# Shift rows of the cross-attentions in two groups of eight heads, under a new order table

## The chip, the cores and the metric

The kernel runs on the 8 cores of one Trainium2 chip, one batch element on each core, without any exchange between cores. The time is that of the slowest core, in microseconds (us) on the device.

## The reference

Two layers over x (8, 512, 256) and a context (8, 64, 256), 16 heads of 16. The kernel counts them as three: 0 is the cross-attention with its feed-forward block, 1 the causal self-attention, 2 the second cross-attention with its feed-forward block.

```python
# layer 0: cross-attention over the context, feed-forward
x = x + softmax(q(x) k(ctx)^T / 4) v(ctx) @ Wo + bo
x = x + gelu(x @ W1 + b1) @ W2 + b2
# layer 1: norm, causal self-attention with rope
x = x + attn(rope(q(ln1(x))), rope(k(ln1(x))), v(ln1(x))) @ sa_wo + sa_bo
# layer 2: norm, cross-attention with rope; norm, feed-forward
x = x + attn(rope(q(ln2(x))), rope(k(ctx)), v(ctx)) @ ca_wo + ca_bo
x = x + gelu(ln3(x) @ fc1_w + fc1_b) @ fc2_w + fc2_b
```

Each softmax is taken with a shift: the largest score of a token and head is subtracted before the exponential.

## The kernel before, in words

A core's 512 tokens are two halves h (0, 1) of two tiles i (0, 1) of 128 tokens. All three layers are cut into steps such as `("cpeak", l, h, i, g)`, and each step has parts on engines in a row: TensorE (PE) computes into one of 8 PSUM banks, ScalarE (ACT) or VectorE (DVE) empties it, GpSimd (POOL) takes elementwise work that needs no bank, SP issues the transfers. Every product is made of three, of high and low parts (`wq_hi`, `wq_lo`), so every weight is loaded to one of 4 `stage` buffers (`wload`), rounded on ACT and subtracted on DVE or POOL (`wsplit`).

`Plan` (L466) walks all steps once before the kernel is built, with prices per part (`KINDS`, `OTHERS`, `PE_TIME`, `CONST_TIME`), and picks on each engine the startable step of highest rank: the way left to the end plus `LEAN`, `NUDGE` and `FAVOUR` for the first half. Only the order and the buffers are taken from it. Each engine then runs its list strictly in that order, waiting on semaphores. `LOADS` is the order of the weight and constant loads on SP, `MOVED` says which step runs on which engine, `FILL` how many products of the identity with itself PE runs ahead of a step (they wait for the step's bank and for `ident` alone).

The steps that the change and the prediction speak of, for a cross-attention l (0 or 2) and half h:

- `heads`: queries. `qflip`: turns them into `qstack`, a column per token. In l = 2 a norm (`stats`, `aggr`, `var`, `rstd`, `center`, `norm`), `turn x`, and the rope steps (`sine`, `rope`, `ropeadd`, `hi`, `lo`) stand around `heads`.
- `cpeak` (i, g): scores of tile i against the context for 8 heads (group g); DVE reduces them to `neg_max` (L1630).
- `shift`: PE turns `neg_max` into rows (L1212), ACT copies them to `max_row` (L1388). `maxrow`: SP sends the rows into `qstack` by two transfers, one per parity of the head (L803), so that the next product subtracts them.
- `cscore` (c = 0 to 3, four heads each): the shifted scores, exponential on ACT (L1393). `cweigh` (w = 0, 1): weighted values, `cscore` 2w and 2w + 1, emptied to `out_t` (L1401). `tokens`, `scale`, `turn a`, `rows`: back to tokens, division by the sum, output weights. Then the feed-forward block: `turn f`, `up`, `hid`, `down`, `out`.
- In layer 1 `peak`, `shift`, `score`, `dscore` (masked on POOL, L1817), `weigh` and `weighed` do the same with four groups of heads.

In layer 0 and 2 the whole of a half had one `shift` step:

```python
bank(("shift", l, h, 0), "act", ..., deps=[("cpeak", l, h, i, g) for i in range(TPH) for g in range(2)])
add(("maxrow", l, h, 0), [("shift", l, h, 0)])
for c in range(GROUPS):
    bank(("cscore", l, h, c), "act", deps=[("maxrow", l, h, 0)], ...)
```

## Time and profile before

| | |
|---|---|
| median of 3 runs | 191.51 us (190.95 to 191.55) |
| the profiled execution | 191.73 us, span of its slowest core (core 1) 190.1 us |
| spans of the 8 cores | 187.2 to 190.1 us |
| busy: PE, DVE, ACT, POOL | 95%, 73%, 61%, 39% |
| PE instructions | 1560 |
| chain that ended last | PE 60%, DMA 13%, DVE 11%, ACT 4%, POOL 4% |

A product whose result comes out is counted as busy until then, so matmuls that follow each other overlap: what one costs PE is the distance of their starts, not the mean length in a row. A product of fp32 operands is two PE instructions in the profile, one of the rounded kind is one. Idle time of an engine stands in brackets, with what ended it.

### The profile page before, as it was taken

How to read it: one execution, taken by the hardware profiler on the slowest of the kernel's cores; microseconds unless marked ns; L12 is line 12 of the kernel's file. 1: busy time of each engine (PE TensorE's matmuls, PEld its weight loads, DVE VectorE, ACT ScalarE, POOL GpSimd, SP SyncE). 2: the span in 40 equal slices, each digit the busy share in tenths (PEclk: the TensorE clock that was granted, in tenths of full speed). 3: DMA queues.
4: the chain of work that ended last, by engine and by line, in shares of the span. 5: the costliest groups of instructions: out<-in, count | busy, mean ns of one | idle time of the engine just before them, and what ended most of it. 6: DMA issues, size and time to landing. Idle time of an engine off the chain costs nothing.

```text
span 190.1 us, 4185 instructions; the slowest of 8 cores (187.2 to 190.1 us)
## 1 busy us (share of the span) xinstructions
PE 179.7 (95%) x1560; PEld 156.1 (82%) x1560; DVE 138.0 (73%) x385; ACT 116.6 (61%) x248; POOL 74.8 (39%) x96
## 2 busy tenths in 40 slices
PE   7999998799999999998899999998999999999992
PEld 5889966499999998997777777776987886999992
DVE  5378965597178898999999997715998776586221
ACT  4379458784735459867987569794517548625440
POOL 5329740133873102497177312638613002321340
PEclk9999999999999999999999999999999999999999
DMA  5997593884000010402020000000000000000101
GB/s 118 253 281 183 177 211 113 184 221 186 0 0 3 0 55 0 114 3 103 15 76 33 5 2 3 4 0 3 0 0 7 0 3 3 2 0 3 55 0 55
DMA packets 7501, 11.77 MB, mean 62 GB/s; under 512 B 1493, under 2 KB 2874, under 8 KB 7482
## 3 DMA queue, kind: packets, MB, share of 16 engines
q1 hardware_dynamic: 7482, 11.51, 22.3%
q8 instruction: 12, 0.20, 0.4%
q14 instruction: 7, 0.06, 0.1%
HBM read 10.89 MB, written 0.52 MB: 60 GB/s over the span
## 4 chain that ended last, share of the span: by engine, by line
PE 60%; DMA 13%; DVE 11%; issue 5%; ACT 4%; POOL 4%; SPq 1%; POOLq 0%; DVEq 0%
PE bank L1038 52%; DMA stage<-in_wq 4%; DVE bank L1638 4%; DMA stage<-in_w 3%; PE bank L1171 3%; DMA stage<-in_wo 3%; DMA ctx_sin<-in_ctx_sin 2%; PE bank L1129 2%; DVE neg_max L1630 2%; POOL wo_lo L1733 1%; ACT kstack L1380 1%; PE bank L1212 1%; DMA qstack<-max_row 1%; DVE neg_max L1638 1%; PE bank L1274 1%
## 5 line engine op out<-in xcount | busy, mean ns | idle before, releaser
L1393 ACT ACTIVATE probs<-bank 128x512 f32<-128x512 f32 x56 | 29.2, 604 | 7.6 <-PE bank L1038 7.4
L1638 DVE CUSTOM_DVE_ANT_0 bank<-bank,behind 128x256 f32<-128x256 f32 (+3 forms) x64 | 29.1, 521 | 0.0
L1417 ACT ACTIVATE gelu<-bank,cols 128x256 f32<-128x256 f32 x32 | 15.1, 477 | 22.2 <-PE bank L1038 22.1
L1817 POOL TENSOR_SCALAR_AFFINE_SELECT probs<-probs 128x256 f32<-128x256 f32 (+1 forms) x24 | 11.9, 504 | 23.0 <-ACT probs L1393 22.6
L1810 POOL TENSOR_TENSOR hid_lo<-gelu,hid_hi 128x256 fp32r<-128x256 f32 x13 | 9.8, 752 | 24.8 <-DVE hid_hi L1666 13.1
L1038 PE MATMUL bank<-turned_hi,up_w_hi 128*128 128x256 f32 x64 | 18.5, 289 | 0.2 <-DVE turned_lo L1532 0.2
L1038 PE MATMUL bank<-down_w_hi,hid_hi 128*128 128x256 f32 x64 | 18.2, 285 | 0.0
L1038 PE MATMUL bank<-turned_hi,up_w_lo 128*128 128x256 f32 x64 | 18.1, 283 | 0.0
L1038 PE MATMUL bank<-turned_lo,up_w_hi 128*128 128x256 f32 x64 | 18.1, 282 | 0.0
L1038 PE MATMUL bank<-down_w_hi,hid_lo 128*128 128x256 f32 x64 | 18.0, 282 | 0.0
L1038 PE MATMUL bank<-down_w_lo,hid_hi 128*128 128x256 f32 x64 | 17.9, 280 | 0.0
L1038 PEld LDWEIGHTS bank<-qstack,kstack 128*128 128x128 f32 x96 | 12.3, 189 | 3.6 <-issue 3.2
L1038 PE MATMUL bank<-qstack,kstack 128*128 128x256 f32 (+1 forms) x96 | 14.5, 291 | 0.6 <-ACT kstack L1380 0.5
L1351 ACT ACTIVATE turned_hi<-bank 128x256 fp32r<-128x256 f32 x28 | 10.2, 392 | 7.1 <-PE bank L1129 7.0
L1038 PE MATMUL bank<-ident 128*128 128x128 f32 x102 | 14.5, 278 | 0.0
L1532 DVE TENSOR_TENSOR turned_lo<-bank,turned_hi 128x256 fp32r<-128x256 f32 x28 | 11.2, 416 | 4.1 <-ACT turned_hi L1351 3.9
L1038 PEld LDWEIGHTS bank<-ident 128*128 128x128 f32 x102 | 12.8, 191 | 1.3 <-issue 1.2
L1038 PE MATMUL bank<-kstack,qstack 128*128 128x256 f32 (+3 forms) x64 | 13.5, 341 | 0.3 <-issue 0.3
L1171 PE MATMUL bank<-ident,split 128*128 128x128 f32 x96 | 13.3, 277 | 0.3
L1038 PEld LDWEIGHTS bank<-turned_hi,up_w_hi 128*128 128x128 f32 x64 | 12.2, 190 | 0.6 <-DVE turned_lo L1532 0.6
L1171 PEld LDWEIGHTS bank<-ident,split 128*128 128x128 f32 x96 | 10.7, 141 | 2.1 <-DVE split L1604 0.9
L1672 DVE TENSOR_TENSOR hid_lo<-gelu,hid_hi 128x256 fp32r<-128x256 f32 x19 | 8.4, 443 | 5.5 <-ACT hid_hi L1417 5.1
(163 smaller groups left out, 508.9 us busy)
## 6 DMA issues: line engine op xcount, KB each, us to landing
stage<-in_w SPq DMA_DIRECT2D x16, 256.0 KB, 4.2
rows_bc<-in_rows SPq DMA_DIRECT2D x1, 896.0 KB, 6.7
norm_rows<-in_norm SPq DMA_DIRECT2D x3, 256.0 KB, 4.4
stage<-in_wq SPq DMA_DIRECT2D x2, 256.0 KB, 4.1
stage<-in_x SPq DMA_DIRECT2D x2, 256.0 KB, 4.6
ctx_ck<-in_ck SPq DMA_DIRECT2D x2, 256.0 KB, 4.8
stage<-in_wo SPq DMA_DIRECT2D x2, 256.0 KB, 5.0
stream<-in_x SPq DMA_DIRECT2D x2, 256.0 KB, 4.9
```

The costliest lines, as they stand in the source:

```text
L1038: return nc.tensor.matmul(out, stationary, moving, start=start, stop=stop, **kw)
L1129: last = nc.tensor.transpose(out[:, k * P:(k + 1) * P], src[:, k * P:(k + 1) * P], ident[:])
L1171: last = nc.tensor.transpose(out[:, n * P:(n + 1) * P], src[:, at:at + 2, :, :].rearrange("p h s e -> p (h s e)"), ident[:])
L1351: last = nc.scalar.activation(turned[h][0][:, :, i * P:(i + 1) * P], src[:, 0:D].rearrange("p (k n) -> p k n", k=KT), ACT.Copy)
L1393: last = nc.scalar.activation(probs[u][:], src[:], ACT.Exp, scale=SCALE)
L1417: last = nc.scalar.activation(into[:], src[:, 0:TH], ACT.Gelu_apprx_tanh, bias=col("b11" if l else "b10", c))
L1532: last = nc.vector.tensor_tensor(turned[h][1][:, :, at], src[:, 0:D].rearrange("p (k n) -> p k n", k=KT), turned[h][0][:, :, at].bitcast(F ...
L1630: last = nc.vector.tensor_reduce(neg_max[h][:, i, 8 * g:8 * g + 8], src[:].rearrange("p (a k) -> p a k", a=8), AX.X, ALU.max, negate=True)
L1638: last = nc.vector.tensor_tensor_reduce(scores, scores, behind[:, T - n_keys:], -1.0, 3e38, ALU.add, ALU.min, neg_max[h][:, i, 4 * g + j:4 ...
L1672: last = nc.vector.tensor_tensor(hid[u][1][:], gelu[u][:], hid[u][0][:].bitcast(F32), ALU.subtract)
L1810: last = nc.gpsimd.tensor_tensor(hid[u][1][:], gelu[u][:], hid[u][0][:].bitcast(F32), ALU.subtract)
L1817: last = nc.gpsimd.affine_select(out=t, in_=t, compare_op=ALU.is_ge, fill=0.0, base=0, pattern=[[0, len(entries)], [1, P]], channel_multip ...
```

## The change

1. `shift` and `maxrow` of the cross-attentions have two steps per half, one per group of 8 heads; a group needs the two `cpeak` of its own heads alone. `cscore` 0 and 1 wait for the first group's rows, 2 and 3 for the second's. That makes four `shift` and four `maxrow` steps more, so eight transfers more, of half the size.
2. `var` of the norms moves from POOL to DVE.
3. `cweigh` of layer 2, half 0, is emptied into the key buffer instead of `out_t`.
4. The plan's prices, `LOADS`, `FILL` (51 products become 29), `MOVED`, `FAVOUR`, `LEAN` and `NUDGE` are new, so nearly every list is in another order.

```diff
-    ("cpeak", 0, 1, 0, 1): 4, ("cscore", 0, 1, 0): 3, ("cweigh", 2, 1, 0): 2, ("cweigh", 2, 1, 1): 2,
-    ("heads", 0, 0, 0): 6, ("heads", 2, 1, 1): 4, ("qflip", 1, 0, 1, 0): 4, ("qflip", 1, 1, 1, 0): 4,
-    ("rows", 2, 0, 0): 1, ("shift", 1, 0, 2): 1, ("shift", 2, 0, 0): 3, ("shift", 2, 1, 0): 1,
-    ("turn", "a", 0, 0, 0): 1, ("turn", "a", 2, 0, 1): 1, ("turn", "f", 2, 0, 0): 2, ("turn", "x", 1, 1, 0): 7,
-    ("turn", "x", 2, 1, 0): 5,
+    ("cpeak", 2, 0, 0, 0): 1, ("cscore", 2, 0, 2): 3, ("cscore", 2, 1, 0): 4, ("cscore", 2, 1, 2): 1,
+    ("peak", 0, 2, 0): 1, ("qflip", 1, 0, 0, 0): 1, ("qflip", 1, 1, 0, 0): 3, ("shift", 1, 0, 0): 1,
+    ("shift", 2, 0, 0): 2, ("turn", "x", 1, 1, 0): 9, ("turn", "x", 2, 1, 0): 2, ("up", 2, 0, 0): 1,
...
-FAVOUR = 35.48
+FAVOUR = 242.15
...
-    ("wload", "wq0", 0), ("const", "few_rows"), ("const", "ident"), ("wload", "x0", 0), ("const", "ctx"),
+    ("wload", "wq0", 0), ("wload", "x0", 0), ("const", "few_rows"), ("const", "ident"), ("const", "ck0"),
...
-            bank(("shift", l, h, 0), "act", **{f"max_row{h}": [("dma", ("maxrow", l, h, 0))]}, deps=[("cpeak", l, h, i, g) for i in range(TPH) for g in range(2)])
-            add(("maxrow", l, h, 0), [("shift", l, h, 0)])
+            for g in range(2):
+                bank(("shift", l, h, g), "act", **{f"max_row{h}": [("dma", ("maxrow", l, h, g))]}, deps=[("cpeak", l, h, i, g) for i in range(TPH)])
+                add(("maxrow", l, h, g), [("shift", l, h, g)])
             for c in range(GROUPS):
-                bank(("cscore", l, h, c), "act", deps=[("maxrow", l, h, 0)], follows=("cscore", l, h, c - 1) if c else None,
+                bank(("cscore", l, h, c), "act", deps=[("maxrow", l, h, c // 2)], follows=("cscore", l, h, c - 1) if c else None,
...
-                    n = 4 if l == 1 else H
+                    n = 4 if l == 1 else H // 2
...
+                elif kind == "var":
+                    _, n, h = step
+                    dve.wait_ge(*end_of("dve", ("aggr", n, h)))
+                    at = slice(TPH * h, TPH * (h + 1))
+                    last = nc.vector.tensor_scalar(inv_std[:, at, 0], moments[:, at, 1], EPS, None, ALU.add)
```

Three places of the new order. First ACT in layer 0, where the exponentials of both halves (`probs`) stand among weights that are rounded from `stage` (`wo0_hi`, `down_w_hi`, `up_w_hi`, `wq1_hi`, `wk1_hi`); before:

```order
L1388 ACTIVATE max_row0<-bank5 16x256
L1330 ACTIVATE wo0_hi<-stage1 128x512
L1372 ACTIVATE qstack1<-bank7 128x4x128
L1330 ACTIVATE down_w_hi<-stage2 128x512
L1393 ACTIVATE probs0<-bank4 128x512
L1388 ACTIVATE max_row1<-bank0 16x256
L1393 ACTIVATE probs1<-bank6 128x512
L1393 ACTIVATE probs2<-bank7 128x512
L1393 ACTIVATE probs3<-bank3 128x512
L1330 ACTIVATE wq1_hi<-stage1 128x512
```

and now, from the second half's first rows to the third and fourth exponential of that half:

```order
L1408 ACTIVATE max_row1<-bank1 8x256
L1413 ACTIVATE probs2<-bank3 128x512
L1413 ACTIVATE probs3<-bank4 128x512
L1350 ACTIVATE up_w_hi<-stage2 128x512
L1420 ACTIVATE out_t0<-bank6 128x256
L1420 ACTIVATE out_t0<-bank0 128x256
L1420 ACTIVATE out_t0<-bank7 128x256
L1420 ACTIVATE out_t0<-bank5 128x256
L1350 ACTIVATE down_w_hi<-stage3 128x512
L1413 ACTIVATE probs4<-bank1 128x512
L1413 ACTIVATE probs5<-bank3 128x512
L1350 ACTIVATE wk1_hi<-stage0 128x512
```

Two exponentials no longer stand behind the other half's `max_row1`; the weights `w20` piece 0 (`down_w_hi` from `stage3`) and `wk1` now stand ahead of and between the second half's.

Second PE in layer 2, half 0, from the last queries turned (`ident,split`) over `cpeak` (`kctx,qstack`), fill products (`ident` with itself), `shift` (`ident,neg_max`) and `turn x` (`ident,feed`) to the queries of the other half (`cq`); before:

```order
L1171 MATMUL bank<-ident,split 128x128 x8
L1038 MATMUL bank<-kctx,qstack 128x128 x16
L1038 MATMUL bank<-ident 128x128 x5
L1129 MATMUL bank<-ident,feed 128x128 x2
L1038 MATMUL bank<-ident 128x128 x3
L1212 MATMUL bank<-ident,neg_max 16x128 x2
L1038 MATMUL bank<-cq_hi,turned_hi 128x256
```

and now:

```order
L1191 MATMUL bank<-ident,split 128x128 x8
L1058 MATMUL bank<-ident 128x128
L1058 MATMUL bank<-kctx,qstack 128x128 x8
L1058 MATMUL bank<-ident 128x128 x2
L1232 MATMUL bank<-ident,neg_max 8x128 x2
L1058 MATMUL bank<-ident 128x128 x2
L1149 MATMUL bank<-ident,feed 128x128 x4
L1232 MATMUL bank<-ident,neg_max 8x128 x2
L1058 MATMUL bank<-cq_hi,turned_hi 128x256
```

Two of the four `cpeak` (8 of the 16 products) have moved ahead of the part shown, and the first group's `shift` stands ahead of `turn x`.

Third POOL in the self-attention, masks of `dscore` (`probs`) and low parts of weights; before, the last weight among them:

```order
L1817 AFFINE_SELECT probs<-probs 128x2x128 x3
L1817 AFFINE_SELECT probs<-probs 128x512
L1733 TENSOR_TENSOR cq_lo<-stage,cq_hi 128x512
L1817 AFFINE_SELECT probs<-probs 128x2x128 x2
L1817 AFFINE_SELECT probs<-probs 128x512
```

and now, from the same place on:

```order
L1836 AFFINE_SELECT probs1<-probs1 128x512
L1757 TENSOR_TENSOR down_w_lo<-stage3,down_w_hi 128x512
L1757 TENSOR_TENSOR cq1_lo<-stage0,cq1_hi 128x512
L1757 TENSOR_TENSOR up_w_lo<-stage1,up_w_hi 128x512
L1757 TENSOR_TENSOR down_w_lo<-stage2,down_w_hi 128x512
L1836 AFFINE_SELECT probs5<-probs5 128x2x128
L1836 AFFINE_SELECT probs1<-probs1 128x2x128
L1757 TENSOR_TENSOR up_w_lo<-stage3,up_w_hi 128x512
L1836 AFFINE_SELECT probs2<-probs2 128x512
L1757 TENSOR_TENSOR down_w_lo<-stage0,down_w_hi 128x512
L1812 TENSOR_TENSOR stream1<-stream0,rows_bc 128x512
```

After the first mask POOL had three weights to subtract (`w11` piece 1, `w21` piece 3, `cq1`) and now has eight, with one `base` (L1812).

## Rows read from the trace of the kernel before

**Rows 1.** Busy time by stage, core 1: PE, PEld, DVE, ACT, POOL, granted clock, DMA share, GB/s.

```profile
0.00:40.50 40.50, 36.60 (x289) 30.07 (x289) 26.83 (x61) 25.22 (x52) 17.55 (x24) 1.00 0.75 191
40.50:70.40 29.90, 29.90 (x253) 29.90 (x253) 21.66 (x51) 16.85 (x39) 12.16 (x9) 1.00 0.18 57
70.40:94.70 24.30, 22.68 (x186) 20.77 (x184) 23.53 (x92) 19.99 (x37) 11.86 (x12) 1.00 0.14 45
94.70:130.70 36.00, 35.89 (x360) 26.16 (x361) 27.82 (x88) 27.35 (x60) 17.30 (x30) 1.00 0.06 17
130.70:161.00 30.30, 29.14 (x268) 23.93 (x266) 24.41 (x59) 15.83 (x36) 8.68 (x12) 1.00 0.01 2
```

**Rows 2.** Timeline of PE, before layer 1: start, length, line, operation, out<-in, count.

```profile
72.02 1.73 PE L1038 MATMUL bank<-ident 128*128 128x128 f32 x14
```

**Rows 3.** Timeline of PE, opening.

```profile
4.85 3.42 PE L1038 MATMUL bank<-few_rows,ident 128*128 128x256 f32 x10
8.10 1.50 PE L1038 MATMUL bank<-ident 128*128 128x128 f32 x12
9.36 0.36 PE L1038 MATMUL bank<-wq_hi,turned_hi 128*128 128x256 f32 x1
```

**Rows 4.** Busy time of PE in two half microseconds of the opening (instructions in brackets).

```profile
5.50:6.00 0.50, 0.50 (x2) 1.00 1.69 229
7.00:7.50 0.50, 0.50 (x4) 1.00 0.64 225
```

**Rows 5.** Timeline of DVE, opening: low part of x.

```profile
6.29 0.69 DVE L1497 TENSOR_TENSOR turned_lo<-stage,turned_hi 128x512 fp32r<-128x512 f32 x1
```

**Rows 6.** Timeline of PE, layer 0: first shifted scores (eight products of `cscore` 0).

```profile
24.01 1.16 PE L1038 MATMUL bank<-qstack,kctx 128*128 128x256 f32 x8
```

**Rows 7.** Timeline of ACT, layer 0.

```profile
26.29 0.37 ACT L1388 ACTIVATE max_row<-bank 16x256 fp32r<-16x256 f32 x1 [1.19 <-PE bank L1212]
26.57 1.52 ACT L1393 ACTIVATE probs<-bank 128x512 f32<-128x512 f32 x3
29.25 0.63 ACT L1330 ACTIVATE wq_hi<-stage 128x512 fp32r<-128x512 f32 x1 [1.16 <-DMA stage<-in_wq]
```

**Rows 8.** The chain that ended last, in order of time, layer 0: start, length, what.

```profile
23.68 5.55 DMA stage<-in_wq
...
31.01 4.48 DMA ctx_sin<-in_ctx_sin
...
37.25 0.98 PE bank L1038 x6
...
40.54 0.55 PE bank L1038 x3
```

**Rows 9.** All of SP's transfers, issue to landing.

```profile
DMA to landing us min/median/max: 2.2/4.3/6.7
```

**Rows 10.** Groups by line: low part of a weight on POOL, mean ns of one behind the comma.

```profile
L1733 POOL TENSOR_TENSOR down_w_lo<-stage,down_w_hi 128x512 fp32r<-128x512 f32 x5 | 6.6, 1316 | 2.6 <-ACT down_w_hi L1330 2.6
```

**Rows 11.** Timeline of DVE, layer 2, half 0.

```profile
139.10 0.48 DVE L1526 SCALAR_TENSOR_TENSOR feed<-feed,inv_std,norm_rows 128x256 f32<-128x256 f32 x1
139.49 1.28 DVE L1630 TENSOR_REDUCE neg_max<-bank 128x8 f32<-128x512 f32 x2
```

**Rows 12.** Timeline of PE, layer 2, half 0.

```profile
140.83 0.39 PE L1212 MATMUL bank<-ident,neg_max 128*16 128x128 f32 x2
...
144.27 1.21 PE L1038 MATMUL bank<-qstack,kctx 128*128 128x256 f32 x8
```

**Rows 13.** The chain that ended last, layer 2, half 1.

```profile
151.86 0.40 PE bank L1212 x2
...
152.68 0.64 SPq L803
...
153.37 1.90 DMA qstack<-max_row
...
155.31 1.66 PE bank L1038 x12
```

More of the change, by code:

```diff
@@ new lines @@
+    ("ropeadd", 1, 1, 1): "pool", ("ropeadd", 2, 0, 0): "pool", ("ropeadd", 2, 1, 0): "pool",
+    ("sine", 1, 0, 0): "dve", ("sine", 1, 0, 1): "dve", ("sine", 2, 0, 1): "dve", ("sine", 2, 1, 0): "dve",
+    ("sine", 2, 1, 1): "dve", ("spread", "ctx0"): "act", ("spread", "q0"): "act", ("up", 0, 0, 2): "act",
[3 rows of a table added]
+    ("up", 2, 1, 4): "act", ("up", 2, 1, 5): "act", ("up", 2, 1, 6): "act", ("wsplit", "w20", 0): "dve",
+    ("wsplit", "w20", 3): "dve", ("wsplit", "w21", 0): "dve", ("wsplit", "wk1", 0): "dve",
@@ L199 @@
+    ("wsplit", "wo1", 0): "dve", ("wsplit", "wq1", 0): "dve", ("wsplit", "wv1", 0): "dve", ("wsplit", "x0", 0): "dve",
+    ("wsplit", "x1", 0): "dve",
 }
@@ L426, with weighed_pool @@
 CHOICES = {"spread": (None, "act")}
+def weighed_pool(l, h):
+    return "key" if (l, h) == (2, 0) else "out_t"
 def key_tiles(h):
@@ L754, in order_steps @@
                             units[same][n] = list(self.holds[s][pool])
-                    t = price(s, part) + port_wait(e, s) + (COLD if e == "pe" and free[e] < now else 0.0)
+                    t = price(s, part) * (2 if e == "pe" and START + 1 < now < SLOW_UNTIL else 1) + port_wait(e, s) + (COLD if e == "pe" and free[e] < now else 0.0)
                     if e == "pe" and SMALL_TILES.get(s[0], 0) != tiles:
@@ L1204, in _ @@
                     else:
-                        maxima = [("cpeak", l, h, i, gg) for i in range(TPH) for gg in range(2)]
+                        maxima = [("cpeak", l, h, i, g) for i in range(TPH)]
                     for end in latest(*[end_of("dve", m) for m in maxima]):
```

384 lines of the change are left out of this document (191 added, 193 removed), and 72 rows, old and new, of tables (LEAN, MOVED, NUDGE).

## The prediction, made before the changed kernel ran

> **What bounds the kernel now.** I read the busy times by stage first, then the chain of waits, then the timelines of the places that they point to. By stage, the reader is to see that TensorE is the bound nearly everywhere: it is busy 29.90 of 29.90 us in the first feed-forward block and 35.89 of 36.0 in the self-attention's second stretch, and the three stages where it stands still are layer 0 (36.60 of 40.50), the norm and keys of layer 1 (22.68 of 24.30) and layer 2's attention (29.14 of 30.30) [rows 1]. That is 3.9, 1.62 and 1.16 us, 6.7 together. The busy time hides more: fill products are work that nobody reads. Fourteen instructions are seven of them and take 1.73 us, 0.25 each [rows 2]; six in the opening take 1.50, the same [rows 3]. Of the 51, 22 go; at 0.21 to 0.25 each that is 4.6 to 5.5 us of TensorE's time. So a gain here is idle time and fills, and it is had only where what they waited for comes sooner. The chain of waits says what that is: in layer 0 the load of `wq1` (5.55 us) and of the rope's sine (4.48), up to the last output weights at 37.25 and the first `up` at 40.54 [rows 8]; in layer 2 the reduction, the shift and the transfer of its rows [rows 13].
>
> The profiled execution took 191.73 us, 0.22 over the median of the three runs. The sum is made against 191.73, and 0.2 is taken off at the end.
>
> **Term A, layer 0: -3.0.** It has three steps.
>
> The opening. The six fills ahead of the first queries hold TensorE from 8.10 to 9.3, and the queries start at 9.36 [rows 3], though the low part of x that they need was done at 6.29 + 0.69 = 6.98 [rows 5]. The change has no fill there and puts three products of `few_rows` in their place. Ten such instructions (five products) took 3.42 us [rows 3], of which the early ones ran at half rate: two instructions began in the half microsecond from 5.5, four in the one from 7.0 [rows 4]. I let the queries start at 7.4: -1.9 there.
>
> The first rows. They now need two of the four `cpeak`, so one reduction less (0.64, half of the 1.28 that two take [rows 11]) stands ahead. 24.01 - 1.9 - 0.6 gives 21.5 for the first shifted scores [rows 6]. In the new order a rounding of `wv1` stands ahead of that copy on ScalarE; its load, issued once POOL has freed a buffer, comes just in time by my count, and if it does not, this step is what is lost.
>
> What follows on ScalarE. Before, two exponentials waited behind the second half's rows, for which ScalarE stood 1.19 us, and then 1.16 us for the load of `wq1` [rows 7]. Now four exponentials and a rounding come first (0.5 each by three in 1.52, 0.63 for a rounding [rows 7]), and the next wait is for `w20` piece 0. That load is issued behind the second half's row transfers, at about 24.0; with 5.0 us to land, between the median of 4.3 and the slowest of 6.7 [rows 9] and near the 5.55 that `wq1` took, ScalarE goes on at 29.0. From there exponentials, `wk1`, exponentials and the turns bring the output weights of the first half to an end at about 34.9, where they now end at 37.25 + 0.98 = 38.2 [rows 8]. One more `turn a` lies ahead of `up` than before, some 0.2. I take -3.0, so `up` at about 37.5. Bounds: a load of 6.7 instead of 5.0 and `wq1`'s rounding ahead of the first gelu take all of it (0); a stage without any stop gives the 3.9 idle and some three fills, 4.6.
>
> The four new shift steps cost TensorE eight turning instructions, 0.11 us each by the spacing of such rows, 0.9 in all; four more copies on ScalarE at up to 0.37 [rows 7], and eight more transfers on SP, 0.64 of issue each [rows 13]. TensorE's 0.9 is spread over the four halves and is inside the terms; ScalarE and SP are idle there most of the time, but loads are queued behind those transfers on SP, which is the 24.0 above.
>
> **Term B, layer 1: -0.8.** The low part of `co1` leaves the stretch in which POOL makes the second half's keys, and goes behind the first masks: 1.3 us on POOL [rows 10], out of the 1.62 that TensorE stands in this stretch [rows 1]. One fill product of the sixteen goes as well. Against that, POOL gets five more weights and one `base` among the masks, 6 x 1.3 = 7.7 us [rows 10], in a stretch in which it is busy 17.30 of 36.0 while TensorE has no slack (35.89 of 36.0) [rows 1]. Room for them is there, but four of them now stand in a row, and a mask that comes due early in that row waits up to 5.2 us, and `weigh` behind it on TensorE waits too. I take +0.5 of the 7.7, since POOL is half idle and TensorE has other heads' scores queued ahead of most masks: -1.3 + 0.5. Bounds +6.4 to -1.8 (all of 7.7 less 1.3; the whole idle time and a fill).
>
> `var` on VectorE in place of POOL is a tiny operation on two columns. It shortens the chain of the norm by less than half a microsecond and puts the same behind other work of VectorE, which has 23.53 of 24.30 filled there [rows 1]; between -0.4 and +0.4, taken as nothing. The move of a value tile into the key buffer issues nothing new: nothing.
>
> **Term C, layer 2: -1.8.** In the first half the norm of the other half (0.48) and then two reductions (1.28) stand on VectorE before the one shift [rows 11]; the shift ran at 140.83 and the first scores followed at 144.27, 3.4 later [rows 12]. The change puts the first group's shift ahead of these two reductions and of `turn x`. It can leave about 1.8 sooner (0.48 + 1.28), so scores 0 and 1 come at about 142.4, and scores 2 and 3 at 143.8, while the first two are still being worked. Between them the fills are fewer: seven of layer 2's 21 go, 7 x 0.25 = 1.75, which agrees. Bounds 0 (the second group's transfers delay the first) to -2.7 (1.16 idle and the fills less two shifts).
>
> **Sum.** 191.73 - 3.0 - 0.8 - 1.8 = 186.1; less 0.2 for the median, **186.0 us**. It agrees with the 22 fills (4.6 to 5.5) and part of the 6.7 idle, less 0.9 for the new turns.
>
> **One rule weighed against the rows.** Eight kilobytes of rows took 1.90 us from the end of the issue to landing, with 0.64 of issue ahead [rows 13]; half as many rows need the same two transfers per group. The Trainium skill, "DMA: Bandwidth & Descriptors", section "Rules for kernel authors", asks to coalesce small transfers, as those under 64 KB are mostly overhead. The row agrees with it, and by that rule the split doubles a fixed cost and brings the scores no sooner: that is the second rival, 187.8. By the row alone a second pair costs one more issue behind the first, 0.6 to 1.3, beside work.
>
> **Rivals.**
>
> *Layer 0 gives nothing.* The loads bound it: the weights that follow are issued no sooner, because their buffers come free by the same POOL and their place on SP is behind more transfers. For it: the chain is 5.55 and 4.48 of load there [rows 8]. Against: both were issued while ScalarE and SP waited for things that now come 2 us sooner. 186.0 + 3.0 = 189.0. Chance 0.22.
>
> *The split brings nothing in layer 2.* The second group's transfers queue with the first's, and one long wait becomes two. 186.0 + 1.8 = 187.8. That the change doesn't do what it says is the same case: a group that still waits for the whole. Against it: the first group's shift is ahead of `turn x` in TensorE's list. Chance 0.11.
>
> *The clock.* Without fills in layer 0, TensorE has two empty stretches, of about 2 us by my estimate, while the rows travel. Rows at the low level, 1.2 GHz, are those of the opening up to about 7.0, where half as many instructions begin as from 7.0 on at 2.4 [rows 4]; the printed granted clock is 1.00 in both, so spacing tells it better. The low stretch lasts at least from 4.85 [rows 3] to 7.0 and at most from 0, so one such fall would cost half of 2.15 to 7.0, 1.1 to 3.5; I take the middle, 2.3: 188.3. Against it: the stops of TensorE in the trace of before that I looked at were not followed by low spacing. The Trainium skill, "TensorE: Matmul & The Clock Gate", section "HAM oscillation — how this bites in real kernels", says that idle stretches let the throttle return, and what follows then runs at the low clock; no run so far shows it for 2 us. Chance 0.06.
>
> *Slower: masks behind weights.* In the self-attention's 36 us the 7.7 us of weights on POOL stand ahead of masks, and TensorE, which has no slack there, waits for nearly all of it. 186.0 + 7.7 - 0.5 = 193.2. It is slower than before from the point where more than some 5.5 + 0.5 of the 7.7 lands on TensorE. For it: four of the weights stand in a row in the new list. Against: POOL has 18.7 idle there [rows 1]. Chance 0.13.
>
> **How the numbers follow.** Forecast 0.48, rivals 0.22, 0.11, 0.06 and 0.13. About 0.3% (0.6 us) is what a measurement of this kernel can tell from no change. The first four cases lie below 191, with a small tail of two at once; the last lies above. So faster 0.79, within 0.3% 0.06, slower 0.15. The range reaches up to 190.6, past the rival at 189.0 with a term B worse by 1.6, and down to 182.5, where A gives 4.6, B 1.8 and C 2.7 (3.5 better): it leaves out the slower rival and a little on either side.
>
> **What would show it.** In the changed profile the first queries start near 7.4, the first shifted scores near 21.5, `up` near 37.5, and ScalarE's wait for `w20` piece 0 ends near 29. In layer 1 TensorE's idle time before the second half's scores shrinks below 1, and the masks' waits stay under half a microsecond together. In layer 2's first half the first scores start near 142.4 and the second group's 1.4 later, with two of the reductions behind the first shift instead of ahead of it. Spacing of products after the new empty stretches tells the clock's rival; idle of TensorE with `probs` from POOL as its releaser tells the slower one; `cscore` 0 waiting for the second group's transfer tells the one on the split. The forecast is wrong if `up` starts later than 39, or if TensorE loses more than 3 us to masks.

## The result, and the profile after

The changed kernel took 190.26 us in the median where the kernel before took 191.3, a ratio of 0.9935 (95% interval 0.9909 to 0.9962). Two repeats on other chips gave 0.9911 (0.9873 to 0.9949) and 0.9874 (0.9846 to 0.9903). It is faster, by 0.6 to 1.3%, where 2.9% was forecast; 190.26 lies just inside the range. One of the 13 timed executions, at 203.97 us, lay in the chip's slower state, and counts, spans and distances over timed runs leave such executions out here and below. The profiled execution took 189.35 us, against 191.73 before: 2.4 us apart, where the medians are 1.04 apart, so this pair of profiles shows more gain than the timed runs.

All eight cores run the same program, so each stage can be timed on every core of the profiled execution, from the first product of one stage to the first of the next:

| stage (TensorE's first product to first product) | before, median core (all eight) | after, median core (all eight) | moved | forecast |
|---|---|---|---|---|
| start to first `up` of layer 0 | 38.83 (37.55 to 40.47) | 37.33 (36.41 to 39.41) | -1.5; slowest core -1.1 | -3.0 |
| `up` to first scores of layer 1 | 48.59 (48.57 to 48.60) | 49.76 (49.74 to 49.78) | +1.17 | -0.8, with the next row |
| scores to the queries of layer 2 | 38.78 (38.77 to 38.79) | 38.02 (37.99 to 38.05) | -0.76 | |
| queries of layer 2 to its first `up` | 33.19 (33.15 to 33.21) | 30.73 (30.71 to 30.74) | -2.46 | -1.8, with the next row |
| that `up` to the end | 29.06 | 29.64 | +0.58 | |
| span | 188.45 (187.2 to 190.1) | 185.46 (184.5 to 187.6) | -3.0; slowest core -2.5 | -5.6 |

Every stage behind the first `up` has one length on all cores in these two profiles, within 0.06 us. Only layer 0 differs between cores, and the time is that of the slowest: it lay 1.65 us over the median core before and 2.1 after. Over the timed runs this distance was 2.5 after on the first chip, 1.1 before and 1.8 after on a second, 1.2 before and 1.5 after on a third. Layer 0 also differs between executions: other profiles, each on another chip, put the median core's first `up` at 37.52 and 38.59 after and at 40.01 before, so the -1.5 is that of one pair.

Busy time by stage on the slowest core after, core 0, cut at these places (columns as in [rows 1], which has core 1 of before):

```profile
0.00:39.41 39.41, 34.65 (x267) 28.54 (x267) 25.48 (x57) 26.07 (x55) 18.34 (x26) 1.00 0.70 199
39.41:89.20 49.79, 47.45 (x397) 46.33 (x397) 38.31 (x116) 27.62 (x59) 25.70 (x20) 1.00 0.10 33
89.20:127.20 38.00, 37.28 (x360) 27.98 (x359) 30.98 (x107) 33.81 (x73) 24.18 (x34) 1.00 0.16 44
127.20:158.00 30.80, 29.85 (x287) 23.87 (x286) 24.85 (x62) 17.98 (x42) 9.80 (x12) 1.00 0.01 2
158.00:187.60 29.60, 26.30 (x220) 26.09 (x220) 14.81 (x40) 12.01 (x29) 6.18 (x8) 1.00 0.06 19
```

The reader is to see that TensorE now stands 4.8 us in layer 0 and 2.3 in the second row, where core 1 of before stood 3.9 and 1.1, though the fills of layer 0 went.

**The opening.** TensorE's timeline, core 1 and then core 0 of the changed kernel, against [rows 3]:

```profile
6.22 1.53 PE L1058 MATMUL bank<-few_rows,ident 128*128 128x256 f32 x6 [1.15 <-DMA ident<-in_ident]
7.40 0.47 PE L1058 MATMUL bank<-wq_hi,turned_hi 128*128 128x256 f32 x1
7.70 0.28 PE L1058 MATMUL bank<-wq_lo,turned_hi 128*128 128x256 f32 x1
7.82 0.28 PE L1058 MATMUL bank<-wq_hi,turned_lo 128*128 128x256 f32 x1
```

```profile
5.79 2.90 PE L1058 MATMUL bank<-few_rows,ident 128*128 128x256 f32 x6 [0.72 <-DMA ident<-in_ident]
8.13 0.78 PE L1058 MATMUL bank<-wq_hi,turned_hi 128*128 128x256 f32 x1
...
10.62 0.41 PE L1058 MATMUL bank<-wq_lo,turned_hi 128*128 128x256 f32 x1
10.84 0.32 PE L1058 MATMUL bank<-wq_hi,turned_lo 128*128 128x256 f32 x1
```

`ident` now lands behind `x0`, and TensorE stands ahead of `few_rows`. On core 1 the queries start at 7.40, as forecast, 0.12 apart. On core 0 products start 0.21 apart up to 10.8: the low clock level, 1.2 in place of 2.4 GHz. The trace's clock records put the first rise to the high level at 4.5 to 7.0 on all eight cores of before, and here at 5.0 to 7.1 on five cores and at 9.9, 10.4 and 10.9 on three (a late clock, below). These three (cores 6, 5, 0) have the three longest spans, 187.0, 187.4 and 187.6; the others 184.5 to 185.8.

**The end of layer 0.** The chain of waits of core 0, up to the first `up`, and ScalarE's timeline there on core 0 and core 1:

```profile
31.05 6.92 DMA stage<-in_w
37.97 0.02 issue
37.99 0.03 ACT down_w_hi L1350
...
38.53 0.38 ACT turned_hi L1371
...
38.93 0.44 DVE turned_lo L1556
...
39.41 0.62 PE bank L1058 x3
```

```profile
37.99 0.63 ACT L1350 ACTIVATE down_w_hi<-stage 128x512 fp32r<-128x512 f32 x1 [1.25 <-DMA stage<-in_w]
```

```profile
34.43 0.63 ACT L1350 ACTIVATE down_w_hi<-stage 128x512 fp32r<-128x512 f32 x1 [0.50 <-DMA stage<-in_w]
```

This load is `w20` piece 2. It is issued at 29.6 on core 1 and lands in 4.8 us, on core 0 at 31.05 and in 6.92. The `turned_hi` that `up` needs are queued behind it on ScalarE.

**Layer 1.** TensorE, VectorE and POOL on core 1 after:

```profile
67.08 0.66 PE L1191 MATMUL bank<-ident,split 128*128 128x128 f32 x4 [0.92 <-DVE key_split L1631]
...
72.70 0.66 PE L1191 MATMUL bank<-ident,split 128*128 128x128 f32 x4 [0.98 <-DVE key_split L1631]
```

```profile
63.97 0.69 DVE L1615 TENSOR_TENSOR feed<-raw,rope_cos 128x512 f32<-128x512 f32 x1
64.58 0.69 DVE L1449 TENSOR_TENSOR sine<-raw,rope_sin 128x512 f32<-128x512 f32 x1
65.18 0.42 DVE L1628 TENSOR_TENSOR split<-raw,split 128x256 f32<-128x256 f32 x1
65.52 1.51 DVE L1631 TENSOR_TENSOR key_split<-raw,key_split 128x256 f32<-128x256 f32 x1
```

```profile
65.41 1.33 POOL L1791 TENSOR_TENSOR raw<-feed,sine 128x512 f32<-128x512 f32 x1 [1.54 <-DVE sine L1449]
```

The low parts (`lo`: `split` and `key_split`) of the first half's first keys stand behind the second tile's `rope` and `sine`, and one of them takes 1.51 us, where the same operation of the second tile takes 0.42, while POOL works on the same kind of tiles. TensorE, which had no wait over 0.15 there before, stands 0.92 and 0.98. For the second of these waits VectorE itself had stood 1.00 for ScalarE's part of the same keys.

In the self-attention's second stretch, from 89.2 to 127.2, TensorE's waits on core 0, with who ended them, their sum, number and the longest, are:

```profile
PE bank L1191 <- POOL key_split L1800: 0.3, 1, 0.3
PE bank L1058 <- ACT kstack L1400: 0.3, 1, 0.3
```

**Layer 2.** TensorE on core 0 after, against [rows 12]:

```profile
138.06 0.38 PE L1232 MATMUL bank<-ident,neg_max 128*8 128x128 f32 x2
...
139.84 0.38 PE L1232 MATMUL bank<-ident,neg_max 128*8 128x128 f32 x2 [0.16 <-DVE neg_max L1654]
...
141.73 0.63 PE L1058 MATMUL bank<-qstack,kctx 128*128 128x256 f32 x4
...
143.00 0.74 PE L1058 MATMUL bank<-qstack,kctx 128*128 128x256 f32 x4
```

The two shifts are 1.8 us apart, and the first scores start without a wait. Four products here are two `cscore`: the second group's follow 1.27 us after the first's, where 1.4 was forecast.

### The profile page after: what moved, and what is told of

The parts are those of the page before. It is cut to its first block, busy times and chain, and to the rows that moved or that the text cites. A ratio compares the mean times of both kernels' runs of the same rounds, so it can differ in the third digit from the quotient of the medians.

```text
span 187.6 us, 4131 instructions; the slowest of 8 cores (184.5 to 187.6 us)
## 1 busy us (share of the span) xinstructions
PE 175.5 (94%) x1524; PEld 152.8 (81%) x1524; DVE 134.4 (72%) x380; ACT 117.5 (63%) x254; POOL 84.2 (45%) x99
## 4 chain that ended last, share of the span: by engine, by line
PE 64%; ACT 9%; DVE 7%; DMA 7%; SPq 7%; issue 4%; POOL 0%; DVEq 0%
PE bank L1058 55%; SPq L817 7%; PE bank L1191 4%; DMA stage<-in_w 4%; ACT kstack L1400 3%; PE bank L1294 2%; DMA ident<-in_ident 2%; PE bank L1149 2%; PE bank L1232 1%; ACT probs L1413 1%; ACT split L1383 1%; ACT qstack L1392 1%; DVE key_split L1631 1%; DMA qstack<-max_row 1%; ACT key_split L1388 1%
## 5 line engine op out<-in xcount | busy, mean ns | idle before, releaser
L1413 ACT ACTIVATE probs<-bank 128x512 f32<-128x512 f32 x56 | 29.9, 595 | 3.9 <-PE bank L1058 3.8
L1662 DVE CUSTOM_DVE_ANT_0 bank<-bank,behind 128x384 f32<-128x384 f32 (+3 forms) x64 | 29.4, 525 | 1.1 <-PE bank L1058 1.0
L1829 POOL TENSOR_TENSOR hid_lo<-gelu,hid_hi 128x256 fp32r<-128x256 f32 x11 | 8.5, 772 | 23.0 <-DVE hid_hi L1690 18.4
L1696 DVE TENSOR_TENSOR hid_lo<-gelu,hid_hi 128x256 fp32r<-128x256 f32 x21 | 8.8, 425 | 10.7 <-ACT hid_hi L1436 10.4
L1191 PE MATMUL bank<-ident,split 128*128 128x128 f32 x96 | 13.2, 276 | 2.4 <-DVE key_split L1631 1.9
L1058 PE MATMUL bank<-qstack,kstack 128*128 128x256 f32 (+1 forms) x96 | 15.0, 291 | 0.0
L1392 ACT ACTIVATE qstack<-bank 128x512 fp32r<-128x512 f32 x17 | 9.7, 592 | 8.1 <-PE bank L1191 8.0
L1058 PE MATMUL bank<-kstack,qstack 128*128 128x384 f32 (+3 forms) x64 | 13.8, 339 | 0.7 <-ACT qstack L1392 0.4
L1757 POOL TENSOR_TENSOR up_w_lo<-stage,up_w_hi 128x512 fp32r<-128x512 f32 x8 | 10.5, 1315 | 5.1 <-ACT up_w_hi L1350 4.9
L1058 PEld LDWEIGHTS bank<-turned_lo,up_w_hi 128*128 128x128 f32 x64 | 12.2, 191 | 0.0
```

Source lines behind the costliest of these rows:

```text
L1058: return nc.tensor.matmul(out, stationary, moving, start=start, stop=stop, **kw)
L1191: last = nc.tensor.transpose(out[:, n * P:(n + 1) * P], src[:, at:at + 2, :, :].rearrange("p h s e -> p (h s e)"), ident[:])
L1392: last = nc.scalar.activation(qstack[h][:, 4 * g:4 * g + 4, t * P:(t + 1) * P], src[:].rearrange("p (a n) -> p a n", a=4), ACT.Copy)
L1413: last = nc.scalar.activation(probs[u][:], src[:], ACT.Exp, scale=SCALE)
L1662: last = nc.vector.tensor_tensor_reduce(scores, scores, behind[:, T - n_keys:], -1.0, 3e38, ALU.add, ALU.min, neg_max[h][:, i, 4 * g + j:4 ...
L1696: last = nc.vector.tensor_tensor(hid[u][1][:], gelu[u][:], hid[u][0][:].bitcast(F32), ALU.subtract)
```

## The experiments

Where an edit moves single steps, the changed kernel's lists were kept, the steps moved in them, and the buffers handed out anew along these lists. Kernels of one group ran on one chip, and where the changed kernel was not among them, it is compared through the kernel before. Distances of the slowest to the median core and shares of cores are over the timed runs of a group; times of stages and clocks are those of the one profiled execution.

### First group: scatter, clock, keys

**The kernel before, unedited.**

> The kernel before itself, to have its spans and clocks core by core. The theory of the late clock (the change lets `ident` land behind `x0`, TensorE stands 0.6 to 1.2 us after the warm-ups, and on some cores the clock then stays at its low level until about 10.6): here `ident` lands in time, every core's queries start with 0.12 us between products, the eight spans lie within 3 us, and few runs show a core whose mean granted clock is under 0.995, clearly fewer than the 10 of 96 of the changed kernel. Rival (the scatter of the slowest core belongs to the chip, whatever the kernel): the same share of cores under 0.995, and the same distance between the median and the slowest core, 2 to 4 us. Ratio 1.000 by both.

Ratio 1.001 (0.9981 to 1.0039). No product of the first queries is 0.21 apart on any core; the slowest core lies 1.15 us over the median one, not 2 to 4; 2 of 80 cores have a mean clock under 0.995 (and 12 of 216 in the runs beside this group, against 10 of 96 after). The wider scatter belongs to the changed kernel. The mean clock does not show a late clock, as it counts what lies ahead of the first record as full speed (core 0 above has 1.000): what it counts are later falls of the clock, so on the first chip falls, too, were more frequent after the change.

**`ident` first again.**

```diff
-    ("wload", "wq0", 0), ("wload", "x0", 0), ("const", "few_rows"), ("const", "ident"), ("const", "ck0"),
+    ("wload", "wq0", 0), ("const", "few_rows"), ("const", "ident"), ("wload", "x0", 0), ("const", "ck0"),
```

> The changed kernel with `few_rows` and `ident` loaded ahead of `x0` again, everything else in its order. Theory of the late clock: TensorE goes from the warm-ups to the products of `few_rows` without a gap over 0.2 us, no core shows 0.21 us between the products of the first queries, the three slow cores lose some 1.3 us at the first shifted scores and 2 us at the first `up`, the slowest core ends near 185.5 in place of 187.6, and the time is 187.0 to 188.5 (ratio 0.978 to 0.986). Rival (layer 0 is bound by the weights' loads on the slow cores, however it opens): time as the changed kernel's, 189.3 to 190.3, the first `up` of the slowest core still at 39 or later.

0.9937 (0.9906 to 0.9969). The clock rose by 7.5 on all eight cores, but TensorE then stood ahead of the queries, for x: they began at 7.5 to 9.4, and on core 4, after 1.89 us of standing, the clock fell again from 9.8 to 13.2, while on core 3 it did not fall after 3.03. The first `up` came at 36.3 to 40.3. The clock part of the theory held, its price did not: the rival's "still at 39 or later" came true.

**Six warm-ups.**

```diff
-WARM_UPS = 4
+WARM_UPS = 6
```

> The changed kernel with six warm-up products in place of four, so that TensorE is busy until `ident` lands. Theory of the late clock: the gap behind the warm-ups goes, the clock rises on every core by about 7, the first queries start at 7.0 to 7.8 on all of them, time 187.0 to 188.5. If the gap is not what holds the clock down, three cores or so still show 0.21 us between products until 10, and the time is 189.3 to 190.5. If the two products more simply cost their length, every core's queries start 0.5 to 1 later and the time is not better.

0.990 (0.9844 to 0.9956). All eight clocks rose by 6.9 and the queries started at 7.1 to 8.0, as the theory has it; yet the time missed its 187.0 to 188.5, and the first `up` still came at 36.2 to 39.2. Something else ends layer 0 on the slow cores.

**`ropeadd` on VectorE.**

```diff
-    ("ropeadd", 1, 0, 0): "pool", ("ropeadd", 1, 0, 1): "pool", ("ropeadd", 1, 1, 0): "pool",
+    ("ropeadd", 1, 1, 0): "pool",
```

> The changed kernel with the two `ropeadd` of layer 1's first half on VectorE, as before the change, in place of POOL (0.69 us in place of 1.3 each). Theory on term B: TensorE's two waits for the low part of these keys (0.92 and 0.98 us) shrink to 0.2 or less each, the first `up` to the first scores of layer 1 takes 48.3 to 48.8 us in place of 49.8, time lower by 1.0 to 1.5. Rival (VectorE, which is full there, passes the 1.2 us on to the second half's norm and keys): the two waits go and waits of the same size come later in the same layer, time within 0.3 of the changed kernel's.

0.9904 (0.9868 to 0.9941), but `up` to scores took 49.84 us: nothing gained. The two waits stayed, 0.99 and 0.97. Neither expectation came true: the waits neither shrank nor moved. The engine of `ropeadd` alone is not the cause.

### Second group: each part by itself

**The changed kernel again.**

> The changed kernel itself, on the same chip as the next three, as their reference. All theories: stages behind layer 0 have the same length on every core as in its first profile: first `up` to first scores of layer 1 49.8 us, these scores to the queries of layer 2 38.0, from there to the second `up` block 30.7. Theory of the late clock: in the records the clock rises at 5 to 7.5 on some cores and at 9.5 to 11 on two to four of the eight, and the latter have the longest spans; time 189.3 to 191.0.

0.9911. Stages 49.75, 38.02 and 30.73; the clock rose at 4.1 to 5.8 on five cores and at 9.7 to 9.8 on three, whose spans are the third, fourth and longest of the eight.

**One warm-up.**

```diff
-WARM_UPS = 4
+WARM_UPS = 1
```

> The changed kernel with one warm-up product in place of four: the suspected cost taken to all cores. Theory of the late clock: TensorE stands from about 2.2 until `ident` lands, the clock rises at 9.5 or later on six of eight cores or more, their queries end 1.3 to 1.6 later than those of a core with an early clock, the median core's span goes from about 185.8 to 187.0 to 187.5 and the distance of the slowest core to the median one falls below 1.5; time 189.5 to 191. Rival (the clock in the opening costs nothing, since layer 0 waits for loads later): the median core stays at 185.5 to 186.2.

0.9943 (0.9916 to 0.9971). TensorE on core 3:

```profile
5.99 2.90 PE L1058 MATMUL bank<-few_rows,ident 128*128 128x256 f32 x6 [3.48 <-DMA ident<-in_ident]
8.33 0.78 PE L1058 MATMUL bank<-wq_hi,turned_hi 128*128 128x256 f32 x1
8.90 0.41 PE L1058 MATMUL bank<-wq_lo,turned_hi 128*128 128x256 f32 x1
```

All eight clocks rose at 9.0 or later. The median core's first `up` came at 38.97 against 37.52 beside it, its span went from 185.70 to 187.34, and the slowest core lay 1.6 over the median in place of 1.8. So between these two profiles the late clock on all cores costs the median one 1.5 us; over the timed runs its span went from 186.29 to 187.04, 0.75 more. Where all have it, a scatter of 1.6 is left, so it is not the only cause. On core 5 TensorE stood 2.1 us ahead of `up`, and the clock fell there from 42.0 to 45.4.

**Layer 2 unsplit.** In TensorE's list, here its first half; the second half and the lists of ScalarE and SP likewise:

```diff
-shift 2 0 0
 turn x 2 1 0
 turn x 2 1 1
-shift 2 0 1
+shift 2 0 0
```

> The changed kernel with one `shift` and one `maxrow` per half in layer 2, at the place of the second group's, all other steps in their order; layer 0 stays split. Theory on term C (the split brings the scores sooner): queries of layer 2 to the second `up` 32.0 to 32.8 us on every core in place of 30.7, and the time 1.3 to 2.0 more than the changed kernel's. Rival (what layer 2 gained is fewer fills and the new order, the first group's rows wait behind the second's): 30.4 to 31.0, time within 0.4.

1.008 (1.0042 to 1.0117), slower than the kernel before, and 33.58 us in place of 30.73: undoing the split costs 2.85 in layer 2, more than expected, in lists that were not laid out anew for one shift (those of before took 33.19). TensorE on core 0, first and second half:

```profile
140.50 0.74 PE L1075 MATMUL bank<-qstack,kctx 128*128 128x256 f32 x4 [1.51 <-DMA qstack<-max_row]
...
153.65 0.74 PE L1075 MATMUL bank<-qstack,kctx 128*128 128x256 f32 x4 [1.47 <-DMA qstack<-max_row]
```

These are the waits for the rows that the split removes (one of 0.27 is left in the changed kernel).

**Layer 0 unsplit,** by the same edit there.

> The changed kernel with one `shift` and one `maxrow` per half in layer 0, at the place of the second group's; layer 2 stays split. If the split carries the gain of layer 0: the median core's first shifted scores come 0.8 to 1.5 later than in the changed kernel (22.0 there) and its first `up` 0.8 to 1.5 later (37.3). Rival (layer 0 is set by the loads of the weights, `up` waits for what they release): first scores later, but the median core's `up` within 0.4 of 37.3.

0.9936 (0.9907 to 0.9965), beside 0.9911: not told apart. The median core's first scores came at 23.26 in place of 22.19, its `up` at 38.23 in place of 37.52. The split gains 1.1 at the scores. The 0.7 at `up` lies between the two expectations, and the changed kernel's own three profiles lie 1.3 apart there, so it is not shown.

### Third group: keys, fills, loads

**Keys' low parts first.** In VectorE's list (the two `ropeadd` leave POOL's):

```diff
 rope 1 0 1
+ropeadd 1 0 1
 heads 1 0 0
 values 0
+lo 1 0 1
 rope 1 0 0
 sine 1 0 0
-lo 1 0 1
+ropeadd 1 0 0
```

> The changed kernel with `ropeadd` of layer 1's first half on VectorE and the low parts of its first tile (`lo` 1 0 1) ahead of the second tile's `rope` and `sine` in VectorE's list. Theory on term B (TensorE's new wait of 0.92 us for these low parts is VectorE's order: they stand behind the second tile's work, and one of them shared its time with POOL): the first wait goes to under 0.2, the second (0.98) shrinks too as ScalarE's four key copies start earlier, and the first `up` to the first scores of layer 1 takes 48.3 to 49.0 us in place of 49.8; time 0.8 to 1.5 lower. Rival (there is too little work for TensorE in that stretch, whoever makes the keys): 49.6 to 49.9, the waits only move to the second tile.

0.9831 (0.9782 to 0.9879), and 48.85 us from `up` to scores in place of 49.75. TensorE on core 1:

```profile
66.76 0.60 PE L1205 MATMUL bank<-ident,split 128*128 128x128 f32 x4
...
71.46 0.83 PE L1163 MATMUL bank<-ident,feed 128*128 128x128 f32 x4 [0.79 <-DVE feed L1564]
...
72.53 0.66 PE L1205 MATMUL bank<-ident,split 128*128 128x128 f32 x4
```

The first wait is gone, and of the second 0.79 stays, now for the norm. As `ropeadd` back on VectorE gave nothing alone, it is the order there, together with it, that gives back 0.90 of the 1.17; the order alone was not tried.

**Warm-ups and fills in layer 0.**

```diff
-WARM_UPS = 4
+WARM_UPS = 6
 FILL = {
+    ("heads", 0, 0, 1): 4, ("rows", 0, 0, 0): 3, ("up", 0, 0, 0): 3,
```

> The changed kernel with six warm-up products in place of four and fill products again in layer 0: four ahead of the first queries, three ahead of the first output weights, three ahead of the first `up`. Theory of the late clock: on every core the clock rises by 7.5 and does not fall again, the queries start at 7.8 to 8.6, the distance of the slowest to the median core falls from about 2.2 to 1.4 or less, few cores have a mean clock under 0.995 (3% as in the kernel before, in place of 10%), and though each fill costs up to 0.25 us on a core that had no wait there, the slowest core gains: time 0.5 to 1.5 lower than the changed kernel's. Rival (fills cost what they take, 2 us): the median core's first `up` 1 to 2 us later than 37.4, time not lower.

0.9874 (0.9834 to 0.9915). All clocks rose by 6.7 and none fell in layer 0; the slowest core lay 1.08 over the median one; 1 of 48 cores had a mean clock under 0.995. But the median core's `up` came at 38.38 and the time is not told apart from the changed kernel's 0.9874 to 0.9935: no gain from the fills is shown.

**Both.**

> Both edits together: the keys' low parts first, and the warm-ups and fills of layer 0. If both theories hold, the gains add: up to scores 48.3 to 49.0, no late clock, time 187.5 to 188.7 where the changed kernel has 189.3 to 190.7, ratio to the kernel before 0.979 to 0.987. If one falls, the other's gain alone remains.

0.9837 (0.9789 to 0.9885): the keys' gain, and no more. On core 6 the clock fell at 84.6, right behind a wait of 1.66 us for ScalarE's `qstack` that is 0.44 on core 0.

**Half of the weights' bytes.**

```diff
-sp.dma_start(stage[u][:], d[w][j]).then_inc(stage_loaded[u], 16)
+n = P if plan.uses[step] == 1 else P // 2
+sp.dma_start(stage[u][0:n, :], d[w][j][0:n, :]).then_inc(stage_loaded[u], 16)
```

> The changed kernel in which every weight load but the first four (the first use of each stage buffer) brings 64 of the 128 rows; the other rows of the buffer stay what they were, so the products use other weights. Theory that the loads set the rest of layer 0's scatter: from the first shifted scores to the first `up` 14.0 to 14.8 us on all eight cores, where the changed kernel has 14.5 to 16.4; the waits for `turned_lo` ahead of the first output weights and the first `up` on the slow cores (1.29 and 0.76) go; the slowest core 1 to 1.5 lower. Rival (this scatter comes from the transfers of rows and the engines' order, not from the weights): 14.5 to 16.4 as before.

0.9846 (0.9803 to 0.9888) with nothing else changed. First scores to `up` took 14.4 to 15.5, the median core 14.7, in place of 14.8 to 16.4 and 15.04 in the second group; the last `up` came at 38.3. So loads do hold the slow cores, though not alone: the expected 14.0 to 14.8 was missed, and waits of 0.78 and 1.34 ahead of `up` were left on cores 0 and 2.

### Fourth group: is it the opening?

**Keys first, six warm-ups and three fills ahead of the first queries.**

```diff
-WARM_UPS = 4
+WARM_UPS = 6
 FILL = {
+    ("heads", 0, 0, 1): 3,
```

> The keys' low parts first, six warm-up products, and three fill products ahead of the first queries only (none ahead of the output weights and `up`). Theory (term A was lost to a late clock on some cores, term B to VectorE's order, and the rest of layer 0's scatter to loads): clock up by 7.5 on all cores, queries from 7.8 to 8.8, first `up` at 37.0 to 39.0, up to scores 48.85, slowest core 185.8 to 186.7 in the profile, ratio to the kernel before 0.978 to 0.985, and at least 0.6 us under the changed kernel with the keys alone mended. Rival (once the keys are mended, the opening is not worth its fills): time equal to that kernel's within 0.4.

**The changed kernel,** and **keys first alone,** beside it.

> The changed kernel on the same chip as the two beside it, as their reference: ratio 0.990 to 0.995, late clocks (9.5 to 11) on two to five of the eight cores, the slowest core 1.5 to 2.5 over the median one.

> The keys' low parts first, alone, a second time with more rounds: 0.9 us under the changed kernel on the same chip (ratio to the kernel before 0.982 to 0.989), up to scores 48.85, late clocks and the scatter of layer 0 as in the changed kernel.

0.9851 (0.9817 to 0.9886), 0.9874 (0.9846 to 0.9903) and 0.9851 (0.9812 to 0.9890). Mending the opening brought nothing on top of the keys: the rival. Nor are the keys alone told apart in time from the changed kernel here; what shows their gain is the stage, 48.87 in place of 49.75. The changed kernel itself missed what was expected of it: six of its eight clocks rose late, at 9.2 to 10.3, and the slowest core lay 1.5 over the median one.

In the first of the three, the first `up` came at 37.9 to 40.1 though all clocks rose by 7.2. The reason stands on its core 1, in ScalarE's and TensorE's timelines and the busy times (granted clock: third number from the right):

```profile
38.69 0.63 ACT L1365 ACTIVATE down_w_hi<-stage 128x512 fp32r<-128x512 f32 x1 [2.51 <-DMA stage<-in_w]
```

```profile
40.10 0.39 PE L1073 MATMUL bank<-turned_hi,up_w_hi 128*128 128x256 f32 x1 [2.02 <-DVE turned_lo L1571]
```

```profile
40.80:44.20 3.40, 3.40 (x19) 3.40 (x17) 2.53 (x7) 2.86 (x6) 0.00 (x0) 0.50 0.03 13
44.30:48.00 3.70, 3.70 (x33) 3.70 (x32) 1.85 (x5) 1.18 (x3) 2.05 (x2) 1.00 0.02 4
```

`w20` piece 2 was late by 2.51 us for ScalarE, TensorE stood 2.02 ahead of `up`, and then the clock was at its low level for 3.4 us: `up` to scores took 50.31 there, in place of 48.85. Three of the eight cores show this fall, after 1.3, 1.4 and 2.0 us of standing. The Trainium skill, "TensorE: Matmul & The Clock Gate", section "HAM oscillation — how this bites in real kernels", tells of such a wait for a transfer that brings the throttle back; the rows agree, and the load costs twice.

### Fifth group: that load

**`w20` piece 2 and `wq1` earlier.** In the order of loads:

```diff
-    ("const", "ctx_cos"), ("wload", "co1", 0), ("const", "rope_sin"), ("fetch", 1), ("const", "norm2"),
-    ("wload", "w20", 2), ("const", "norm1"), ("wload", "wq1", 0), ("const", "rows_late"),
+    ("const", "ctx_cos"), ("wload", "w20", 2), ("wload", "wq1", 0), ("const", "rope_sin"), ("fetch", 1),
+    ("const", "norm2"), ("wload", "co1", 0), ("const", "norm1"), ("const", "rows_late"),
```

> The changed kernel with `w20` piece 2 and `wq1` loaded ahead of `co1`, `rope_sin`, the second half of x and `norm2` in place of behind them. Theory on term A (on the slow cores the end of layer 0 is the load of `w20` piece 2: issued as sixth of eight transfers in a row, it takes 4.8 us on a fast core and 6.9 to 8 on the slow ones, ScalarE waits 0.5 to 1.25 for it with the `turned_hi` of the second half and of `up` queued behind, and TensorE waits 0.8 to 2.1 ahead of `up`): ScalarE's wait for it goes, TensorE's ahead of `up` falls under 0.4 on every core, first shifted scores to first `up` 14.2 to 15.0 on all cores in place of 14.5 to 16.4, time 0.6 to 1.3 under the changed kernel's, and no fall of the clock at 38 to 42. Rival (other transfers in the same burst are late in its place): the same 14.5 to 16.4, with the wait at `wk1`, `co1` or the rope tables.

0.9840 (0.9827 to 0.9852). ScalarE on core 3, a core with a late clock:

```profile
36.02 0.39 ACT L1381 ACTIVATE turned_hi<-bank 128x256 fp32r<-128x256 f32 x1 [0.58 <-PE bank L1159]
36.30 0.62 ACT L1360 ACTIVATE down_w_hi<-stage 128x512 fp32r<-128x512 f32 x1
```

The wait is gone on all eight cores, `up` follows on TensorE at 38.20 without one, and the last `up` of the eight cores comes at 38.3; the slowest core lies 1.0 over the median one. First scores to `up` took 14.4 to 15.6, a little more than expected. No clock fell in the profiled execution ahead of its last 2 us. One move in the order of loads brings the ratio about where the keys bring it. The edit moves `wq1` with piece 2 and puts `co1` and three others behind them, so how much is piece 2's alone is not separated.

**Keys and load.**

> The same loads, and the keys' low parts first. Both theories: up to scores 48.85, scores to `up` in layer 0 as in the run before, time 187.2 to 188.4 (ratio 0.974 to 0.982), under both kernels.

0.9787 (0.9763 to 0.9812), 187.27 us in the median: the gains add, and here the keys' is clear of noise in the time too.

**Keys, load, six warm-ups and two fills ahead of the first queries.**

> The same with six warm-up products and two fills ahead of the first queries. If the loads no longer set the end of layer 0, the clock of the opening does: here all clocks rise by 7.5, queries at 7.5 to 8.5, first `up` within 1 us of each other on the eight cores, and the time is 0.3 to 0.8 under the run before. If the opening is not worth its products even then: the same time within 0.4.

0.9770 (0.9753 to 0.9787), 186.93 us in the median, the best kernel here. TensorE on core 3:

```profile
1.28 5.13 PE L1077 MATMUL bank<-warm_tile 128*128 128x256 f32 x12 [1.28 <-DVE few_rows L1481]
6.25 1.46 PE L1077 MATMUL bank<-few_rows,ident 128*128 128x256 f32 x6
7.55 0.61 PE L1077 MATMUL bank<-ident 128*128 128x128 f32 x4
7.91 0.37 PE L1077 MATMUL bank<-wq_hi,turned_hi 128*128 128x256 f32 x1
```

All clocks rise by 6.5. The median core gains 0.4 over the run before it; the two intervals overlap, so the opening's worth is not settled.

## Why the prediction was right in direction and wrong in size

**Term A is the step that failed,** from its opening on: it was priced on core 1 of the profiled execution, the slowest of eight, as if its waits were the kernel's. Core 1 was itself the core whose clock rose last (7.0) and whose `up` came last (40.47, the median core's 38.83). After the change core 1 had its queries at 7.40 (7.4 forecast), first scores at 21.88 (21.5) and `up` at 36.41 (37.5). But there it is the fastest of the eight, so this agreement is in part luck, and the time is that of another core, at 39.41. Step by step, where the forecast took -1.9 for the opening, -0.6 for the rows and -0.5 behind them, the median core gained 1.1, 0.4 and nothing (15.33 from scores to `up` before, 15.29 after).

For the time even this is too much. The stages behind layer 0 have one length and come to -1.47 together. The medians are 1.04 apart on the first chip, and the ratios give 1.7 and 2.4 on the two others, so layer 0 with its scatter gave +0.4, -0.2 and -1.0 on the slowest core, in place of -3.0. Of the some 4.5 us that the sum is off on the first chip, term A has about 3.4 and term B 1.2. (The sum itself comes to 185.9, not 186.0.)

Two things hold the slow cores. The late clock: one warm-up puts it on all eight cores and costs the median one 1.5 us in the profile; but taking it away alone shortened the time in no run beyond noise. And loads that arrive late, `w20` piece 2 above all: moved ahead, with `wq1`, it gave a ratio of 0.984, and the waits for it went on all cores. The forecast had a wait of ScalarE for piece 0 at 29; on core 0 that rounding started at 29.28 without one, and the wait came at piece 2. Of the rivals, "layer 0 gives nothing" came nearest for the slow cores, with a load that stands behind others on SP and has work queued behind it on ScalarE; with term B's miss its 189.0 becomes 190.2. "The clock" came true in the opening and, in one of the changed kernel's three profiles, behind a wait ahead of `up` (core 3, a fall at 40.8), but in none as placed, while the rows travel.

**Term B had the wrong sign:** +0.4 in place of -0.8. Its -1.3 took the 1.62 us that TensorE stood in that stretch for POOL's work on the second half's keys. The waits of the trace of before, from 70.4 to 94.7, name no POOL:

```profile
PE bank L1038 <- ACT kstack L1380: 0.5, 1, 0.5
PE bank L1038 <- issue: 0.3, 1, 0.3
PE bank L1171 <- DVE neg_max L1638: 0.3, 1, 0.3
```

So there was no such wait to remove, and what was missed is the first half's keys, +1.17: VectorE's new order there, and the move of `ropeadd` to POOL, have no term in the sum. The masks cost nothing: of core 0's two waits from 89.2 to 127.2 neither is for a mask. So the "slower" rival is out, and the 0.5 taken for it was not paid. That stretch gained 0.76: TensorE stands some 0.4 less on core 1, and two fill products and one `shift` fewer lie in it, the `shift` now ahead of it.

**Term C was right:** -1.9 against -1.8. Part of the -2.46 is no gain but work that moved: eight products of `tokens` stand behind the first `up` now (220 instructions there in place of 212), and the +0.58 there belongs to them. The -1.9 agrees with the seven fills that went. The mechanism is shown by its undoing: unsplit, two waits of 1.5 us for the rows come back. First scores started 14.5 after the queries of layer 2, 16.5 before. The Trainium skill's rule to coalesce many small transfers ("DMA: Bandwidth & Descriptors", section "Rules for kernel authors") would, as the prediction read it, have had the split bring nothing; the unsplit run, 2.85 us longer in this stage, shows otherwise: here eight small transfers beside other work beat four larger ones that are waited for. In layer 0 the split gains 1.1 at the first scores; what is left at `up` is not clear of scatter.

The moves of `var` and of the value tile were not tried by themselves. That the clock rises late on some cores and not on others is seen, not explained.

## What to carry to other kernels

Time every stage on all cores before pricing a change on one: here a stage with one length everywhere was the program's, the one with scatter waited for arrivals and for the clock, and there the waits of one execution's slowest core were not the kernel's. Read from the list of waits who ended those that a change is to remove. Look through the whole queue of the engine that rounds or copies loaded data, for the load that stands ahead of the work on the path, and move that load in the issue order first. Whether a fill product that keeps the clock up is worth its time stayed open here; removing a wait was worth more than filling it.

## What the runs showed of the hardware

- In the changed kernel a gap of 0.6 to 0.8 us between the warm-ups and the next products went with a first rise of the clock at 9.9 to 10.9, in place of 4.5 to 7.0 before, on three of eight cores; three others with gaps of 0.7 to 1.2 rose at 5.4 to 5.6. Over all twenty profiles every rise at 9.0 or later came with such a gap, of 0.56 or more, and without one no core rose later than 7.5.
- In layer 0, five falls of the clock in five profiles came after TensorE had stood 1.7 to 2.4 us, and three in one profile after 1.3 to 2.0. One more, at 84.6 in the run with both edits, came after 1.66. As long stands were also followed by none: 2.25 ahead of `up` on core 2 of layer 2 unsplit, 3.03 in the opening on core 3 of `ident` first.
- Two transfers of the same size, issued at the same place of the program, took 4.8 us on one core and 6.9 on another in one execution.
- A VectorE operation of 0.42 us took 1.51 while POOL ran one of 1.33 us beside it.
